# A causal mask moved from TensorE's scores to VectorE's probabilities, in a two-layer attention kernel

**Trace summary.** How to read it: one execution, slowest core, us unless ns; L and a number is a source line. 1 busy time by engine, 2 the same in 40 slices (tenths; PEclk the granted TensorE clock), 3 DMA queues, 4 the chain that set the end, 5 groups by cost and what they waited for, 6 DMA issues and landing times. The chain is left out here.

```text
span 1954.4 us, 30523 instructions
## 1 busy us (share of the span) xinstructions
PE 1748.9 (89%) x10240; PEld 1254.8 (64%) x10241; DVE 1011.8 (52%) x2245; ACT 753.6 (39%) x1378; POOL 625.7 (32%) x590
## 2 busy tenths in 40 slices
PE   6999997997899999999999585999999999999960
PEld 5888876995444444444443364778787787878750
DVE  5656655234776776776760376433424324141428
ACT  3222224331346555655656333333424324141410
POOL 2511122231256666666667355000000000000015
PEclk9999998997789999999999787999999999999995
DMA  6222224674022132122000675414134134040028
GB/s 217 77 76 102 76 76 143 206 234 131 17 76 63 28 87 61 29 87 61 20 12 6 215 244 187 153 35 160 61 128 161 49 145 161 27 166 27 33 82 283
DMA packets 120144, 205.26 MB, mean 105 GB/s; under 512 B 17368, under 2 KB 50904, under 8 KB 119928
## 3 DMA queue, kind: packets, MB, share of 16 engines
q1 hardware_dynamic: 90608, 120.13, 19.4%
q0 software_dynamic: 22656, 71.99, 10.3%
q10 hardware_dynamic: 6792, 12.06, 1.7%
HBM read 135.82 MB, written 68.16 MB: 104 GB/s over the span
## 5 line engine op out<-in xcount | busy, mean ns | idle before, releaser
L1342 POOL TENSOR_TENSOR sa_pair_sum<-sa_probs 128x512 f32<-128x512 f32 (+1 forms) x320 | 367.7, 1171 | 206.8 <-ACT sa_probs L1314 205.4
L1314 ACT ACTIVATE sa_probs<-sa_psS 128x512 f32<-128x512 f32 (+1 forms) x640 | 323.3, 562 | 270.8 <-PE sa_psS L1262 136.5
L1245 PE MATMUL sa_psM<-stack_k,stack_q 96*128 96x512 f32 (+3 forms) x640 | 277.0, 448 | 18.9 <-DVE sa_piece_max L1376 7.8
L1376 DVE TENSOR_REDUCE sa_piece_max<-sa_psM 128x1 f32<-128x512 f32 x384 | 249.0, 681 | 83.3 <-PE sa_psM L1245 82.7
L1262 PE MATMUL sa_psS<-stack_q,stack_k 97*128 97x512 f32 (+1 forms) x640 | 250.4, 400 | 8.9 <-DMA stack_q<-sa_shift 6.6
L1245 PEld LDWEIGHTS sa_psM<-stack_k,stack_q 96*128 96x128 f32 x640 | 128.7, 204 | 129.8 <-DVE sa_piece_max L1376 52.6
L2099 DVE TENSOR_TENSOR ex_inner<-ex_gate,ex_psU 128x512 f32<-128x512 f32 x72 | 49.3, 686 | 249.5 <-PE ex_psU L186 249.5
L1944 POOL DMA_DIRECT2D raw_g<-L_ffn_WgT_in x7 | 5.3, 762 | 456.8 <-DVE ex_lo_g L2089 456.8
L1283 PE MATMUL sa_psO<-sa_probs,sa_v 128*32 128x512 f32 (+1 forms) x1280 | 148.4, 583 | 3.1 <-ACT sa_values L1321 2.6
L1372 DVE CUSTOM_DVE_ANT_0 sa_masked<-sa_psM,mask 128x128 bf16<-128x128 f32 (+3 forms) x256 | 121.1, 480 | 53.2 <-PE sa_psM L1245 50.1
L1262 PEld LDWEIGHTS sa_psS<-stack_q,stack_k 97*128 97x128 f32 x640 | 124.0, 195 | 38.2 <-ACT sa_probs L1314 14.8
(11 more groups left out here) (257 smaller groups left out, 3455.5 us busy)
## 6 DMA issues: line engine op xcount, KB each, us to landing
raw_g<-L_ffn_WgT_in POOLq DMA_DIRECT2D x8, 2048.0 KB
raw_u<-L_ffn_WuT_in POOLq DMA_DIRECT2D x8, 2048.0 KB
raw_d<-L_ffn_WdT_in POOLq DMA_DIRECT2D x8, 2048.0 KB
ex_x<-rows_dram SPq DMA_DIRECT2D x44, 256.0 KB, 2.6
outs_dram<-la_zeros SPq DMA_DIRECT2D x8, 1280.0 KB, 5.5
outs_dram<-ex_y ACTq DMA_DIRECT2D x36, 256.0 KB, 2.0
stack_k<-k_hi_dram SPq DMA_DIRECT2D x48, 128.0 KB
stack_q<-q_hi_dram SPq DMA_DIRECT2D x96, 64.0 KB
```

Of the source, the lines that this page charges most:

```text
L1245: ins = nc.tensor.matmul(bank[:, 0:width], q_st[own][j][0:R, tile * P:(tile + 1) * P], k_st[own][j][0:R, p * QB:p * QB + width], start=Tru ...
L1314: nc.scalar.activation(probs[i % 2][j][:, r, first:QB], psS[u % NB][:, first:QB], ACT.Exp, scale=SCALE).then_inc(probs_ready, 1)
L1342: nc.gpsimd.tensor_tensor(pair_sum[i % 2][j][:, first:QB], probs[i % 2][j][:, 0, first:QB], probs[i % 2][j][:, 1, first:QB], ALU.add).then ...
L1376: nc.vector.reduce_max(piece_max[:, j, t, p:p + 1], psM[at % TAKES % NB][:, 0:width], AX_X).then_inc(max_taken, 1)
```

**Timings so far.**

| | before |
|---|---|
| time, median of 3 runs | 1958.57 us (1956.85 to 1959.31) |
| the profiled execution's own time | 1956.13 us |
| its span in the profile | 1954.4 us |
| TensorE busy | 1748.9 us (89%) |
| VectorE busy | 1011.8 us (52%) |
| ScalarE busy | 753.6 us (39%) |
| GpSimd busy | 625.7 us (32%) |

**Computes.**

```python
q, k, v = (xn @ W.T for W in (Wq, Wk, Wv))          # 16 heads of 32 channels
attn = jnp.einsum('bqhd,bkhd->bhqk', q, k) * scale
causal = jnp.tril(jnp.ones((s, s), bool))
attn = jnp.where(causal[None, None], attn, -jnp.inf)
attn = jax.nn.softmax(attn, axis=-1)
h = jnp.einsum('bhqk,bkhd->bqhd', attn, v).reshape(b, s, hid)
```

**Patch.** The probabilities of a diagonal pair are masked after the exponential. VectorE sets 128 columns of the second tile to zero, and multiplies the two 128x128 triangles of a head by a table of ones and zeros, in one instruction of 256 columns. The mask matmuls and their bf16 tables are gone. On the diagonal, the second tile's scores, exponentials and values leave out the first 128 queries, which are masked as a whole. The values and the pair sums wait for the triangles. The semaphores on which TensorE waits for loaded stacks are one for each block of 512 columns, where there was one for each head too.

```diff
-        "c_later": later, "c_laterT": np.ascontiguousarray(later.T), "c_before": before,
+        "c_later": later, "c_laterT": (later.T == 0).astype(f), "c_before": before,
...
-        self.stack_loaded = [[[self.semaphore(nc, f"stack_loaded{b}{c}{j}") for j in range(HG)] for c in range(NQ)] for b in range(2)]
-        self.first_loaded = [[self.semaphore(nc, f"first_loaded{c}{j}") for j in range(HG)] for c in range(NQ)]
+        self.keep = ctx.enter_context(nc.sbuf_tensor("keep", [P, P], F32))
+        self.stack_loaded = [[self.semaphore(nc, f"stack_loaded{b}{c}") for c in range(NQ)] for b in range(2)]
+        self.first_loaded = [self.semaphore(nc, f"first_loaded{c}") for c in range(NQ)]
...
                 if q < NQ:
                     plan.append(("scores", q, i, j, r))
+                    if i >= 2 * q and r == 0 and j >= 2:
+                        plan.append(("triangle", q, i, j - 2))
+                if behind and before[1] >= 2 * (before[0] % NQ) and r == 0 and j < 2:
+                    plan.append(("triangle",) + before + (j + 2,))
...
-                            if t == 0 and p == 0:
+                            if j == 0 and t == 0 and p == 0:
 
                                 uses = m + (q >= NQ) if b == 0 else m + 1
                                 if own == 0 and isinstance(n, int) and n == 0:
-                                    pe.wait_ge(g.first_loaded[q % NQ][j], 16 * STACK_LOADS)
+                                    pe.wait_ge(g.first_loaded[q % NQ], 16 * STACK_LOADS)
                                 else:
-                                    pe.wait_ge(stack_loaded[own][q % NQ][j], 16 * STACK_LOADS * uses)
+                                    pe.wait_ge(stack_loaded[own][q % NQ], 16 * STACK_LOADS * uses)
...
                             first = span(q, i)
                             slot = psS[u % NB]
                             kt = 2 * i + r
+                            first += P * r * (i >= 2 * q)
                             ins = nc.tensor.matmul(slot[:, first:QB], k_st[b][j][0:R + 1, kt * P:(kt + 1) * P],
                                                    q_st[b][j][0:R + 1, q * QB + first:(q + 1) * QB], start=True, stop=True)
-                            if kt >= TQ * q:
-
-                                masked = maskT16[:] if r else maskT16[:, P:2 * P]
-                                ins = nc.tensor.matmul(slot[:, first:first + P * (r + 1)], ident16[:], masked,
-                                                       start=False, stop=True, skip_group_check=True)
                             ins.then_inc(scores_done, 1)
                         elif kind == "values":
                             _, q, i, r = item
-                            first = span(q, i)
+                            diagonal = i >= 2 * (q % NQ)
+                            first = span(q, i) + P * r * diagonal
                             own = b if q >= 0 else 1 - b
                             at = pair_at[(q, i)]
                             reach(pe, probs_ready, n, UNITS, (at + 1) * HG * 2 - 1 + r)
+                            if diagonal:
+                                reach(pe, triangle_done, n, 2 * NQ * HG, diagonals(q, i) * HG)
                             if r == 0:
                                 if i == 0:
                                     reach(pe, sums_out, 2 * n, NQ, 2 * q - 1)
...
-                            first = span(q, i)
+                            first = span(q, i) + P * r * (i >= 2 * q)
                             nc.scalar.activation(probs[i % 2][j][:, r, first:QB], psS[u % NB][:, first:QB], ACT.Exp,
                                                  scale=SCALE).then_inc(probs_ready, 1)
...
                             for j in range(HG):
                                 reach(pool, probs_ready, n, UNITS, (at * HG + j + 1) * 2)
+                                if i >= 2 * (q % NQ):
+                                    reach(pool, triangle_done, n, 2 * NQ * HG, (diagonals(q, i) - 1) * HG + j + 1)
                                 nc.gpsimd.tensor_tensor(pair_sum[i % 2][j][:, first:QB], probs[i % 2][j][:, 0, first:QB],
                                                         probs[i % 2][j][:, 1, first:QB], ALU.add).then_inc(sums_ready, 1)
...
+                        elif kind == "triangle":
+                            _, q, i, j = item
+                            at = pair_at[(q, i)]
+                            first = span(q, i)
+                            tile = probs[i % 2][j]
+
+                            reach(dve, values_done, n, PAIRS * 2, (at - 1) * 2)
+                            reach(dve, sums_ready, n, PAIRS * HG, (at - 2) * HG + j + 1)
+                            nc.vector.memset(tile[:, 1, first:first + P], 0.0).then_inc(blank_ready, 1)
+                            reach(dve, blank_ready, n, 2 * NQ * HG, (diagonals(q, i) - 1) * HG + j + 1)
+                            reach(dve, probs_ready, n, UNITS, (at * HG + j + 1) * 2)
+                            flat = tile[:].rearrange("p r t -> p (r t)")[:, first:first + QB + 2 * P]
+                            both = flat.rearrange("p (a t) -> p a t", t=P)[:, ::QB // P + 1, :]
+                            nc.vector.scalar_tensor_tensor(out=both, in0=both, scalar=3.0e38, in1=keep[:].unsqueeze(1).to_broadcast([P, 2, P]),
+                                                           op0=ALU.min, op1=ALU.mult).then_inc(triangle_done, 1)
                         elif kind == "turn":
```

More of the change, by code:

```diff
@@ L128, in place_stacks @@
         self.sa_ident = ctx.enter_context(nc.sbuf_tensor("sa_ident", [P, P], F32))
-        self.ident16 = ctx.enter_context(nc.sbuf_tensor("ident16", [P, P], BF16))
         self.mask16 = ctx.enter_context(nc.sbuf_tensor("mask16", [P, QB], BF16))
-        self.maskT16 = ctx.enter_context(nc.sbuf_tensor("maskT16", [P, 2 * P], BF16))
-        self.stack_loaded = [[[self.semaphore(nc, f"stack_loaded{b}{c}{j}") for j in range(HG)] for c in range(NQ)] for b in range(2)]
-        self.first_loaded = [[self.semaphore(nc, f"first_loaded{c}{j}") for j in range(HG)] for c in range(NQ)]
+        self.keep = ctx.enter_context(nc.sbuf_tensor("keep", [P, P], F32))
+        self.stack_loaded = [[self.semaphore(nc, f"stack_loaded{b}{c}") for c in range(NQ)] for b in range(2)]
+        self.first_loaded = [self.semaphore(nc, f"first_loaded{c}") for c in range(NQ)]
     def stacks(self, nc, ctx, name):
@@ L978, in _ @@
                     for j in range(HG):
-                        g.load_k(pool, 0, 0, c, j, g.first_loaded[c][j])
-                        g.load_q(pool, 0, 0, c, j, g.first_loaded[c][j])
+                        g.load_k(pool, 0, 0, c, j, g.first_loaded[c])
+                        g.load_q(pool, 0, 0, c, j, g.first_loaded[c])
                 pool.wait_ge(row_set, HG)
@@ L1013, in masks @@
                 def masks():
-                    nc.vector.memset(g.maskT16[:, 0:P], MASKED).then_inc(masks_ready, 1)
                     nc.vector.tensor_copy(g.sa_ident[:], ident[:]).then_inc(masks_ready, 1)
-                    nc.vector.tensor_copy(g.ident16[:], ident[:]).then_inc(masks_ready, 1)
                     dve.wait_ge(masks_loaded, 32)
@@ L1019, in masks @@
                     nc.vector.tensor_copy(g.mask16[:, QB - P:QB], later[:]).then_inc(masks_ready, 1)
-                    nc.vector.tensor_copy(g.maskT16[:, P:2 * P], laterT[:]).then_inc(masks_ready, 1)
+                    nc.vector.tensor_copy(g.keep[:], laterT[:]).then_inc(masks_ready, 1)
                 def step(c, b, more):
@@ L1035, in _ @@
                 run(dve, front, step)
-                dve.wait_ge(masks_ready, 6)
+                dve.wait_ge(masks_ready, 4)
 def softmax_plan(first, last):
@@ L1118, in softmax_attention @@
         q_st, k_st, stack_loaded = g.q_st, g.k_st, g.stack_loaded
-        ident, ident16, mask16, maskT16 = g.sa_ident, g.ident16, g.mask16, g.maskT16
+        ident, mask16, keep = g.sa_ident, g.mask16, g.keep
         v = [sb(f"v{b}", [P, NT, P]) for b in range(2)]
@@ L1146, in softmax_attention @@
         probs_ready = sem("probs_ready")
+        blank_ready = sem("blank_ready")
+        triangle_done = sem("triangle_done")
         sums_ready = sem("sums_ready")
@@ L1159, in softmax_attention, with diagonals @@
         pair_at[(-1, 2 * NQ - 1)] = -1
-        STACK_LOADS = 5
+        STACK_LOADS = 5 * HG
+        def diagonals(q, i):
+            return 2 * q + i - 2 * (q % NQ) + 1
         def used(at, count):
@@ L1207, in group @@
                             _, c, j = item
-                            g.load_k(sp, n + 1, 1 - b, c, j, stack_loaded[1 - b][c][j])
-                            g.load_q(sp, n + 1, 1 - b, c, j, stack_loaded[1 - b][c][j])
+                            g.load_k(sp, n + 1, 1 - b, c, j, stack_loaded[1 - b][c])
+                            g.load_q(sp, n + 1, 1 - b, c, j, stack_loaded[1 - b][c])
                             if j == HG - 1:
@@ L1324, in _ @@
```

(4 more changed lines are left out.)

**Effect.** The edit cost 6.8% of the run time.

| | before | after |
|---|---|---|
| time, median of 4 runs | 1957.71 us (1955.26 to 1959.31) | 2090.53 us (2089.91 to 2091.17) |
| ratio | | 1.0677, 95% interval 1.066 to 1.0694 |
| the profiled execution's own time | 1956.13 us | 2090.43 us |
| its span in the profile | 1954.4 us | 2088.6 us |
| TensorE busy in the span | 1748.9 us | 1798.5 us |

The kernel is slower by 6.8%, 133 us. The forecast was 2006 us, from 1955 to 2035 us. From the start of the first values matmuls to that of the last sums matmuls, the stretch grew from 585.5 to 719.8 us, by 134.3 us: the whole loss lies in the softmax attention.

What follows compares the result with a forecast made beforehand. In softmax attention TensorE and VectorE share the limit, VectorE's row of maxima and triangles delaying the values. 1958.6 us plus 51 us for about 30 diagonal pairs minus 3 us for the last two gives 2006 us, between 1955 and 2035 us.

Steps and rivals of the forecast that it cites:

- VectorE's row sets the burst: Softmax attention, diagonal bursts: VectorE's idle time lies behind the burst, so values wait for the fourth triangle, starting 2.3 us later.
- The strongest way to the other side: Softmax attention: triangles fit VectorE's idle third, TensorE keeps 31 us of masks and 8 us of values; about 1918 us; faster 0.20.
- The price of a diagonal pair: Softmax attention: net loss for each diagonal pair, 2.3 - 0.4 - 0.24 = about 1.7 us; about 30 of 32 pairs, 51 us.
- 2.3 us for four triangles: VectorE in a diagonal burst: 0.39 us for 256 columns plus 0.19 us memset, 0.58 us a triangle; four take 2.3 us.
- 0.4 us for the masks taken from TensorE: TensorE in a diagonal burst: of 0.96 us of removed masks only some 0.4 us counts, as it waits for VectorE sooner.
- 0.24 us for narrower values: Values matmuls of each diagonal pair: the blank block leaves them, a quarter of the second half of 1.92 us, saving 0.24 us.
- The last two diagonal pairs: Last group of softmax attention, where maxima have run out: the last two diagonal pairs gain 1.4 us each.

**Why the prediction was right in direction and wrong in size.**

The main cause: masking on VectorE puts four triangles (for each head a memset and a multiply) into each diagonal burst, the run of maxima and scores before the values of a diagonal pair. They stand in a row with the maxima that TensorE waits for, and the values wait for the fourth. Without the triangles and the waits for them the changed kernel takes 1950.6 us; with them it takes 2090.5 us. They cost 140 us, and the rest of the change, without the mask matmuls and with narrower shapes, is worth 8 us. Of the 133 us lost, some 84 us are VectorE's longer row at full clock and some 50 us TensorE's slower clock; this split is an estimate, worked out below.

- **VectorE's row sets the burst: right.** The forecast said that VectorE's idle time lies behind the burst, so four triangles move the values back. In a burst read line by line in both traces, the values start 0.10 us behind the fourth triangle, 7.15 us after the burst's first matmul in place of 4.26 us.
- **The strongest way to the other side, 1918 us by triangles that fit into VectorE's idle third: did not come.** VectorE is busy for 469 of the stage's 721 us after the change, so a third is still idle, but hardly any of it in the diagonal bursts: 0.3 us on average of the 7.9 us from a burst's first maximum matmul to its values (28 bursts with maxima). An average share doesn't say where the idle time lies.
- **The price of a diagonal pair, 1.7 us: the term that was mis-sized.** It was put together from 2.3 us for four triangles, less 0.4 us for the masks taken from TensorE, less 0.24 us for narrower values. With TensorE's clock mostly held at 2.4 GHz by added matmuls, the intervals from one start of values to the next that end on a diagonal pair grew by 35 us where only the later pair is a diagonal one (12 of them, 90.7 to 125.8 us together) and by 64 us where both are (19, 134.9 to 198.7 us): 2.9 and 3.4 us each. The second figure still holds 34 us of slow clock, 5 us before the change. In the 20 of these intervals that have hardly any of it (none before, 0.2 us in all with the added matmuls), the growth is 54 us, 2.7 us each. Two things were wrong. The triangles take longer, 2.6 us for the four in the burst read line by line against 2.3 us; two of its multiplies lie beside GpSimd's adds. And nothing of the masks' 0.4 us is left: with the triangles and their waits taken out, TensorE reaches the values of this burst sooner, in 3.78 us in place of 4.26 us, but with VectorE's last maxima still to do; with the wait for the fourth triangle that lead is gone. These two make 2.4 of the 2.7 us; where the last 0.3 us come from stays open. At 2.7 us, the 31 intervals that end on a diagonal pair come to 84 us; the forecast had 48 us in all.
- **TensorE's clock: put at nothing, without a reason.** All prices were those of a clock that had stayed at 0.97 in that stage. In the slower kernel the time at 1.2 GHz rose from 36 to 239 us. With zeros multiplied in the gaps it fell to 88 us and the kernel went from 2090.5 to 2059.1 us. So 31 us of the 133 us came back with the clock, and some is left in the 88 us. The intervals right behind a diagonal pair, up to the values of a pair off the diagonal, show the clock by itself: seven that kept their clock in both the kernel before and the filled one did not grow, whereas all twelve grew by 20 us together in the changed kernel, with 59 us at 1.2 GHz against 9 us before. An estimate of the clock's whole price is what the 84 us leave of the 133 us, some 50 us. So of the 84.5 us by which the forecast was short, the price of a pair makes some 36 us and the clock most of the rest. With the triangles on a scratch tile that nothing waits for, the same filling took 17.6 us from the kernel.
- **The last two diagonal pairs, which were to gain 1.4 us each: wrong.** The intervals that end on them grew by 0.4 and 3.6 us (6.24 to 6.63 and 4.30 to 7.93 us). There were no maxima to wait for, but the values still waited for the triangles; there too multiplies of 1.25 and 1.52 us lie beside GpSimd's adds, and 5.9 us of the last interval were at 1.2 GHz.

How the 140 us divide between VectorE's work and the wait for it, by times: with the same two instructions on a scratch tile, so that nothing waits for them, the kernel takes 2025.2 us, 75 us over the kernel without triangles, and 57 us over it with TensorE's gaps filled as well. With all waits kept and triangles cut to one column of each block it takes 2032.6 us, 82 us over it. The two together make 140 us, less than their sum: each lengthens the same bursts. Neither is clean: on the scratch tile the multiplies met GpSimd's adds more often and took 82 us in place of 66 us, and with one column the memset and the multiply of a triangle still took 0.2 to 0.6 us in the burst read. How much of the loss goes when VectorE's multiplies don't meet GpSimd's adds was not tried; in the changed kernel they cost some 12 us of VectorE's time (66.0 us busy, and 128 at the 0.425 us of an undisturbed one make 54.4 us).

**What to carry to other kernels.**

Before work moves to an engine with a low busy share, look whether it is idle in the very stretch where the new work must run, and what will wait for the last of it; a wait on an engine that lags by some buffers costs the lag as well as the work: with triangles of one column the two still came to 82 us here, though short instructions and GpSimd's adds have a share in that. Work taken from an engine that already waits for another is worth little: taking away 256 mask matmuls and narrowing shapes gave 8 us. And a stall of TensorE has a second price, the slower clock behind it, some 50 of 133 us here; add it to the sum where bursts thin out.

**What the runs showed of the hardware.**

TensorE's clock fell after short waits. In the burst before the slow stretch that the clock records put at 930.63 to 944.28 us, its matmuls waited for banks of maxima for 0.34 and 0.64 us, and then for 1.62 us for the fourth triangle; the clock fell within that last wait. At the end of the slow stretch, the sixteen values matmuls took 3.61 us as a block, where the next block at full clock took 1.92 us. The timeline of TensorE after the change:

```profile
927.14 0.50 PE L1251 MATMUL sa_psM<-stack_k,stack_q 96*128 96x512 f32 x1 [0.64 <-DVE sa_piece_max L1383]
...
928.68 0.44 PE L1251 MATMUL sa_psM<-stack_k,stack_q 96*128 96x384 f32 x1 [0.34 <-DVE sa_piece_max L1383]
...
931.64 1.51 PE L1288 MATMUL sa_psO<-sa_probs,sa_v 128*32 128x256 f32 x16 [1.62 <-DVE sa_probs L1403]
...
940.85 3.61 PE L1288 MATMUL sa_psO<-sa_probs,sa_v 128*32 128x512 f32 x16
...
950.13 1.92 PE L1288 MATMUL sa_psO<-sa_probs,sa_v 128*32 128x512 f32 x16
```

The Trainium skill, TensorE: Matmul & The Clock Gate, section "HAM oscillation — how this bites in real kernels", tells of a matmul kernel that waits for DMA in each tile loop, falls back to the slow clock every time and pays half of the throttled time. The trace agrees that stalls in each round bring the slow clock, here by VectorE and with shorter waits: after the change each of the 31 intervals that end on a diagonal pair holds about 1 us of it or more. By that half, the 151 us of slow clock that the filling took away would be worth 75 us, an estimate from that page; the measured gain was 31 us, and where the slow clock lay made the difference. In the twelve intervals from one start of values to the next that end on a diagonal pair and begin off the diagonal, 27 us of slow clock went away and the time stayed (124.9 and 125.8 us); in the twelve right behind a diagonal pair, 33 us went away and 15 us of time, near the half. Intervals from one diagonal pair to the next gave 21 us for 96.

Matmuls of zeros by zeros, added into the bursts, kept the clock up: 239 us at 1.2 GHz became 88 us, and with triangles that hold up nothing 140 us became 20.5 us. Taking the masks away and narrowing the shapes, with no triangles put in, raised it from 36 to 70 us; that the masks had filled gaps would explain it, and was not tested by itself.

VectorE's multiply with both inputs in SBUF takes 0.42 us alone and up to 1.52 us beside an add of GpSimd, and ends some 0.28 us behind it. In the changed kernel the 88 multiplies that began with no add running took 0.424 to 0.427 us, and all 24 longer ones began while an add ran. The Trainium skill, SBUF — State Buffer, section "SBUF: two separate sides", says that such an instruction and a GpSimd one that reads SBUF share a pair of ports, and that the later of the two waits for the whole of the other. The trace agrees: the add from 852.34 to 853.61 us, the multiply begun at 853.15 and ended at 853.89 us.
